# Two reads per round of maxima, the third score tile behind the exponent tiles, and work pieces, stores and loads laid anew

### What is the reference?

```python
q = split_heads(hidden_states @ w_q, 20)
k = split_heads(text @ w_k, 20)
v = split_heads(text @ w_v, 20)
out_text = merge_heads(sdpa(q, k, v))              # softmax(q k^T / 4) v
out_ip = merge_heads(sdpa(q, k_ip, v_ip, mask=ip_mask(bbox)))
out = (out_text + out_ip) @ w_out + b_out + residual
```

### What was edited?

A round of three maximum tiles is read in two instructions, the first over two banks and the second over one, each with a semaphore of its own. TensorE makes the first two tiles of a round ahead of the exponent tiles and the third behind them, where it waits for the earlier third read. The maxima run three visits ahead instead of two, the row of negated maxima is made at visit 14 instead of 15, and the order of heads within a key tile is (2, 0, 3, 1). The pieces of other work are laid out anew: K pieces of group 0 come first, the Q and K pieces of group 1 come ahead of its output tiles, and nine V tiles are made a batch early instead of eight. SyncE issues a group's pack behind the loads of K and Q, and in group 1 the output stores and the pack behind the store of K. The context of the next batch is loaded in two sets of chunks, each behind the K piece that read the same columns last.

```diff
@@ -36,7 +36,7 @@
 ROWS = STACK + PARTS
 SIDES = 2
 SIDE = 128 // SIDES
-HEADS_IN_TURN = (0, 2, 1, 3)
+HEADS_IN_TURN = (2, 0, 3, 1)
 RING = 3
 EXPS = FULL * GH + GH // 2
 BLOCKS = (0, 0, 1)
@@ -48,7 +48,7 @@
 BANKS = 3
 VISITS = FULL * GH // BANKS + 1
 ROUNDS = VISITS
-LEAD = 2
+LEAD = 3
 CHUNKS = FULL // 4
 WIDE = 512
 PAIRS = GH // SIDES * QT
@@ -58,9 +58,9 @@
 SCALE = float(DH) ** -0.5
 NEG = -10000.0
 GRID_W, GRID_H = 32, 16
-V_EARLY = 8
+V_EARLY = 9
 PV_AT = {0: FULL, 2: 0, 3: 1, 4: 2, 6: 3, 7: 4, 8: 5, 10: 6, 11: 7, 12: 8, 14: 9, 15: 10, 16: 11}
-NEG_AT = 15
+NEG_AT = 14
 
 
 def work_plan(first, last):
@@ -76,22 +76,21 @@
         assert at == total
 
     put(0, ("Q", 2), 3, (0, 3))
-    put(0, ("V", 8), 4, (1, 4))
-    put(0, ("V", 9), 4, (2, 2), (3, 2))
-    put(0, ("V", 10), 4, (4, 2), (5, 2))
-    put(0, ("V", 11), 4, (6, 2), (7, 2))
-    put(0, ("V", 12), 4, (8, 1), (9, 3))
-    put(0, ("K", 3, 0), 4, (10, 1), (11, 1), (12, 2))
-    put(0, ("K", 3, 1), 4, (13, 3), (14, 1))
+    put(0, ("K", 3, 0), 4, (1, 3), (2, 1))
+    put(0, ("K", 3, 1), 4, (3, 1), (4, 1), (5, 2))
+    put(0, ("V", 9), 4, (6, 1), (7, 1), (8, 2))
+    put(0, ("V", 10), 4, (9, 3), (10, 1))
+    put(0, ("V", 11), 4, (11, 2), (12, 2))
+    put(0, ("V", 12), 4, (13, 4))
     put(0, ("IP", 2), 1, (16, 1))
+    put(1, ("Q", 3), 3, (0, 3))
+    put(1, ("K", 4, 0), 4, (1, 3), (2, 1))
+    put(1, ("K", 4, 1), 4, (3, 1), (4, 1), (5, 2))
     if not first:
-        put(1, ("OUT", 0), 4, (0, 1), (1, 3))
-        put(1, ("OUT", 1), 4, (2, 1), (3, 1), (4, 2))
-        put(1, ("OUT", 2), 4, (5, 4))
-        put(1, ("OUT", 3), 4, (6, 1), (7, 1), (8, 2))
-    put(1, ("Q", 3), 3, (9, 3))
-    put(1, ("K", 4, 0), 4, (10, 1), (11, 1), (12, 2))
-    put(1, ("K", 4, 1), 4, (13, 3), (14, 1))
+        put(1, ("OUT", 0), 4, (6, 2), (7, 2))
+        put(1, ("OUT", 1), 4, (8, 1), (9, 3))
+        put(1, ("OUT", 2), 4, (10, 2), (11, 2))
+        put(1, ("OUT", 3), 4, (12, 1), (13, 3))
     put(1, ("IP", 3), 1, (16, 1))
     put(2, ("Q", 4), 3, (0, 3))
     put(2, ("IP", 4), 1, (1, 1))
...
@@ -130,7 +130,7 @@
 
 
 SPLITS = tuple((("Q", g + 2), ("K", g + 3, 0), ("K", g + 3, 1)) for g in range(NG))
-SCALE_AT = (1, 0, 1, 1, 1)
+SCALE_AT = (2, 2, 1, 1, 1)
 INVERT_AT = 2
 
 
@@ -155,7 +155,7 @@
 PRO_PLAN += [(("Q", 0), (0, 3, 3), 0), (("KIP",), ALL, 0), (("IP", 0), ALL, 0), (("K", 1, 0), ALL, 0), (("K", 1, 1), ALL, 0)]
 PRO_PLAN += [(("Q", 1), (0, 3, 3), 0), (("IP", 1), ALL, 0), (("VIP",), ALL, 0)]
 PRO_PLAN += [(p, half, 1) for p in [("V", t) for t in range(4)] + [("K", 2, 0), ("K", 2, 1), ("V", 4), ("V", 5)] for half in HALVES]
-PRO_PLAN += [(("V", 6), ALL, 1), (("NEG", 0), ALL, 0), (("V", 7), ALL, 2)]
+PRO_PLAN += [(("V", 6), ALL, 1), (("NEG", 0), ALL, 0), (("V", 7), ALL, 2), (("V", 8), ALL, 1)]
 assert sum(n for _, _, n in PRO_PLAN) == ROUNDS + LEAD
 PRO = [piece for piece, turn, _ in PRO_PLAN if begins(turn)]
 PRO_ORDER = {p: n for n, p in enumerate(PRO)}
...
@@ -434,26 +435,26 @@
                 for g in range(NG):
                     group_no = b * NG + g
                     if g == 0 and not first:
+                        if b > 1:
+                            sp.wait_ge(out_stored, (b - 1) * QT * 16)
                         sp.dma_start(xres[:, :, :], x[b - 1].rearrange("(t p) d -> p t d", p=128))\
                           .then_inc(residual_loaded, 16)
                     if group_no:
                         normalise(group_no - 1)
-                    if g == 1:
-                        if not first:
-                            for t in range(QT):
-                                store_out(b - 1, t, number(("OUT", t)))
-                        pack(group_no - 1, 0, None if first else number(("OUT", QT - 1)))
-                    elif group_no:
-                        pack(group_no - 1, (g - 1) % NG, None)
                     if group_no + 2 < B * NG:
                         slot_free(group_no + 2)
                         load_k(group_no + 2)
                         store_q(group_no + 2)
                         load_q(group_no + 2)
-                    if g == 2 and not first:
-                        sp.wait_ge(out_stored, b * QT * 16)
+                    if group_no and g != 1:
+                        pack(group_no - 1, (g - 1) % NG, None)
                     if group_no + 3 < B * NG:
                         store_k(group_no + 3)
+                    if g == 1:
+                        pack(group_no - 1, 0, None if first else number(("OUT", QT - 1)))
+                        if not first:
+                            for t in range(QT):
+                                store_out(b - 1, t, number(("OUT", t)))
 
             batches(body)
             end = len(PRO) + FIRST_WORK + (B - 2) * LOOP_WORK + len(work_order(False, True))
@@ -551,7 +552,7 @@
                     ip_piece(piece[1], number(("Q", piece[1])), b + (2 if piece[1] >= NG else 1))
                 elif kind == "V":
                     if piece[1] == 0 and begins(turn):
-                        pe.wait_ge(ctx_next_loaded, (b + 1) * CT * 16)
+                        pe.wait_ge(ctx_next_loaded, (b + 1) * 2 * CT * 16)
                     v_piece(piece[1], range(turn[0], turn[1]))
                 elif kind == "OUT":
                     if piece[1] == 0 and begins(turn):
@@ -593,6 +594,11 @@
                 if taken > 0:
                     pe.wait_ge(max_taken, taken)
 
+            def begin_third(n, r):
+                taken = n * (ROUNDS - 1) + r - 1 if n else r - 2
+                if taken > 0:
+                    pe.wait_ge(max_third_taken, taken)
+
             def max_tile(n, r, k):
 
                 i, slot = (r - 1) * BANKS + k, n % RING
@@ -621,8 +627,12 @@
                 if r == 0:
                     max_rest(n)
                 else:
-                    for k in range(BANKS):
+                    for k in range(BANKS - 1):
                         max_tile(n, r, k)
+
+            def max_third(n, r):
+                begin_third(n, r)
+                max_tile(n, r, BANKS - 1)
 
             def exp_tile(n, at):
 
@@ -707,6 +717,8 @@
                 for _ in range(beside):
                     r = next(rounds)
                     max_round(r // ROUNDS, r % ROUNDS)
+                    if r % ROUNDS:
+                        max_third(r // ROUNDS, r % ROUNDS)
 
             def body(b, first, last):
                 plan = work_plan(first, last)
@@ -720,8 +732,11 @@
                             pe.wait_ge(neg_loaded, (group_no + 1) * 32)
                         for at in tiles_at(v):
                             exp_tile(group_no, at)
-                        if n is not None and r == 0:
-                            max_round(n, r)
+                        if n is not None:
+                            if r:
+                                max_third(n, r)
+                            else:
+                                max_round(n, r)
 
                         if v == NEG_AT and group_no + 1 < B * NG:
                             pe.wait_ge(work_empty, work_number(b, ("NEG", g + 1), first, last))
...
@@ -892,21 +908,26 @@
                 last.then_inc(work_empty, 1)
 
             def take_max(n, r):
-                dve.wait_ge(max_scores, n * EXPS + SIDES + r * BANKS)
+
+                count = n * EXPS + SIDES + r * BANKS
                 if r == 0:
-                    out_at = tile_max[:, :, CHUNKS, :].rearrange("p q s -> p s q")
-                    scores = max_bank[:, 0:SIDES, :].rearrange("p s (q k) -> p s q k", k=TAIL)
-                else:
-                    i = (r - 1) * BANKS
-                    flat = tile_max[:, i // (SIDES * CHUNKS), :, :].rearrange("p k s -> p (k s)")
-                    out_at = flat[:, i % (SIDES * CHUNKS):i % (SIDES * CHUNKS) + BANKS]
-                    scores = round_place(n, r)[:, :, :]
-                nc.vector.reduce_max(out_at, scores, AX.X).then_inc(max_taken, 1)
+                    dve.wait_ge(max_scores, count)
+                    nc.vector.reduce_max(tile_max[:, :, CHUNKS, :].rearrange("p q s -> p s q"),
+                                         max_bank[:, 0:SIDES, :].rearrange("p s (q k) -> p s q k", k=TAIL), AX.X).then_inc(max_taken, 1)
+                    return
+                i, place = (r - 1) * BANKS, round_place(n, r)
+                flat = tile_max[:, i // (SIDES * CHUNKS), :, :].rearrange("p k s -> p (k s)")
+                at = i % (SIDES * CHUNKS)
+                dve.wait_ge(max_scores, count - 1)
+                nc.vector.reduce_max(flat[:, at:at + 2], place[:, 0:2, :], AX.X).then_inc(max_taken, 1)
+                dve.wait_ge(max_scores, count)
+                nc.vector.reduce_max(flat[:, at + 2:at + 3], place[:, 2, :], AX.X).then_inc(max_third_taken, 1)
 
             def negative_parts(group_no):
 
                 parts = neg_parts[:, :].rearrange("p (s a m) -> p s a m", s=SIDES, a=PARTS)
                 dve.wait_ge(max_taken, (group_no + 1) * ROUNDS)
```

(31 more changed lines are left out.)

### What does the profiler show before the change?

How to read it: one execution, slowest core, us unless ns; L and a number is a source line. 1 busy time by engine, 2 the same in 40 slices (tenths; PEclk the granted TensorE clock), 3 DMA queues, 4 the chain that set the end, 5 groups by cost and what they waited for, 6 DMA issues and landing times.

```text
span 2130.7 us, 42231 instructions
## 1 busy us (share of the span) xinstructions
PE 1921.7 (90%) x17944; PEld 755.6 (35%) x17944; DVE 1291.3 (61%) x1025; ACT 1203.1 (56%) x2364; POOL 301.9 (14%) x356
## 2 busy tenths in 40 slices
PE   6888999979999799988999789998999989999777
PEld 2333333323333234333333333333333333343222
DVE  5665665646656566556666476565665656656650
ACT  0265666646655466555666466554665546665564
POOL 4001111121101111111110111102110121111000
PEclk9998999989999899999999899998999989999897
DMA  8405344254433533344333533335344253334201
GB/s 223 78 22 130 65 78 79 64 135 69 73 76 63 139 69 77 65 111 105 62 73 66 129 73 66 75 69 138 61 83 80 61 140 71 68 73 88 46 9 40
DMA packets 93229, 175.56 MB, mean 82 GB/s; under 512 B 37937, under 2 KB 62386, under 8 KB 89202
## 3 DMA queue, kind: packets, MB, share of 16 engines
q1 hardware_dynamic: 86066, 144.55, 34.5%
q0 software_dynamic: 5536, 27.67, 3.8%
q10 hardware_dynamic: 1440, 0.66, 0.1%
HBM read 117.75 MB, written 48.82 MB: 78 GB/s over the span
## 4 chain that ended last, share of the span: by engine, by line
PE 60%; DVE 22%; DMA 9%; SPq 4%; issue 3%; ACT 2%; ACTq 1%; POOLq 0%; POOL 0%
DVE tile_max L904 19%; PE max_bank L602 17%; PE pv_bank L654 14%; PE work_bank L480 7%; PE work_bank L513 7%; PE exp_bank L638 6%; DMA q_stack<-neg_rows 4%; PE work_bank L491 2%; PE work_bank L529 2%; DMA scratch_q<-q_parts 2%; DMA q_stack<-scratch_q 2%; PE max_bank L613 1%; ACT probs L815 1%; SPq L364 1%; SPq L367 1%
## 5 line engine op out<-in xcount | busy, mean ns | idle before, releaser
L904 DVE TENSOR_REDUCE tile_max<-max_bank 128x3 f32<-128x1536 f32 (+1 forms) x672 | 1159.6, 1726 | 726.0 <-PE max_bank L602 625.4
L815 ACT ACTIVATE probs<-exp_bank 128x512 f32<-128x512 f32 x1920 | 1007.7, 598 | 560.6 <-PE exp_bank L638 559.1
L602 PE MATMUL max_bank<-k_stack,q_stack 48*128 48x512 f32 x1896 | 471.6, 471 | 97.4 <-DVE tile_max L904 82.3
L654 PE MATMUL pv_bank<-probs,v_ones 128*17 128x512 f32 x3840 | 536.7, 622 | 0.0
L638 PE MATMUL exp_bank<-q_stack,k_stack 50*128 50x512 f32 x1920 | 425.3, 410 | 28.2 <-DMA q_stack<-neg_rows 26.8
L602 PEld LDWEIGHTS max_bank<-k_stack,q_stack 48*128 48x128 f32 x1896 | 191.2, 188 | 488.2 <-DVE tile_max L904 446.7
L638 PEld LDWEIGHTS exp_bank<-q_stack,k_stack 50*128 50x128 f32 x1920 | 244.5, 190 | 98.3 <-DMA q_stack<-neg_rows 35.4
L480 PE MATMUL work_bank<-ctxt,wk 128*32 128x400 f32 x2560 | 262.2, 513 | 14.3 <-DMA ctxt<-in_ctx_t 11.2
L513 PE MATMUL work_bank<-wv,ctxt 128*32 128x320 f32 x3072 | 247.6, 438 | 0.8 <-ACT vip L755 0.5
L1049 POOL TENSOR_TENSOR k_parts<-k_full,zero 128x400 fp32r<-128x400 f32 x80 | 68.2, 852 | 759.8 <-ACT k_full L755 754.7
L513 PEld LDWEIGHTS work_bank<-wv,ctxt 128*32 128x32 f32 x3072 | 91.3, 110 | 155.0 <-issue 86.8
(11 more groups left out here) (90 smaller groups left out, 675.5 us busy)
## 6 DMA issues: line engine op xcount, KB each, us to landing
k_stack<-scratch_k SPq DMA_DIRECT2D x240, 200.0 KB, 6.0
scratch_k<-k_parts SPq DMA_DIRECT2D x80, 400.0 KB, 4.7
ctxt<-in_ctx_t POOLq DMA_DIRECT2D x28, 800.0 KB, 9.5
q_stack<-scratch_q SPq DMA_DIRECT2D x240, 64.0 KB, 2.3
scratch_q<-q_parts SPq DMA_DIRECT2D x80, 128.0 KB, 6.6
r_wide<-scratch_r SPq DMA_DIRECT2D x40, 256.0 KB
o_t<-o_sum SPq DMA_DIRECT2D x160, 32.0 KB, 2.0
xres<-in_x SPq DMA_DIRECT2D x8, 640.0 KB, 6.7
```

The costliest lines, as they stand in the source:

```text
L602: nc.tensor.matmul(round_place(n, r)[:, k, :], exact(q_stack[stack, slot, c, t * 128:(t + 1) * 128]), exact(k_stack[stack, slot, c, chunk ...
L654: last = nc.tensor.matmul(pv_bank[h * 32:h * 32 + VW, :], v_ones[:, v_slot(b, kt), head * VW:(head + 1) * VW], p, start=(kt == 0), stop=(k ...
L815: nc.scalar.activation(dst, exp_bank[:, at % BANKS, :], ACT.Exp, scale=SCALE).then_inc(probs_ready, 1)
L904: nc.vector.reduce_max(out_at, scores, AX.X).then_inc(max_taken, 1)
```

### What were the times without the change?

| | before |
|---|---|
| median of three timed runs | 2131.28 us |
| profiled execution, its own time | 2132.55 us |
| its span | 2130.7 us |
| mean granted TensorE clock | 0.952 |
| TensorE matmuls busy | 1921.7 us (90%) |
| VectorE busy | 1291.3 us (61%) |
| ScalarE busy | 1203.1 us (56%) |
| GpSimd busy | 301.9 us (14%) |
| reads of the maxima, busy and mean of one | 1159.6 us, 1726 ns |
| idle before them | 726.0 us |

### Did it help?

Faster: a run takes 7.0% less time than it did.

The kernel after takes 1982.6 us (median of four runs, 1970.3 to 1989.3); the kernel before takes 2127.8 us in the same comparison. The ratio is 0.930, with a 95% interval of 0.922 to 0.938: some 145 us less. The prediction was 1950 us in a range of 1905 to 2015.

A forecast was written before the change was run, and what follows sets the result against it. The prediction took TensorE, 90% busy, to bound the kernel. Savings of 75 (loop), 45 (q stack), 25 (negated maxima) and 38 (clock) sum to 183 us of 2131, giving 1948, stated as 1950 us, range 1905 to 2015.

The forecast's parts named there:

- the loop: Light visits: TensorE and VectorE alternate in 2.58 us rounds; splitting the read takes away 75 of 82 us of waits.
- the negated maxima: TensorE's 26.8 us of waits on the row of negated maxima: maxima ending a visit earlier save 25 us.
- The step on the q stack: Group 1: earlier query piece, later stores and context load from visit 2 save 45 of 49.5 us of waits.
- The cost of the second read: VectorE's maxima: two reads take about 1.85 us together against 1.77; busy time rises some 40 us, off the path.
- way to no gain: Context load still delays K and q stacks, third tile closes a 2.65 us loop: about 2140 us; chance 0.01 slower.
- The clock: Behind each of seven q stack stalls, lower granted clock loses about 5.5 us; 38 us saved in all.
- TensorE's own work would not grow: TensorE's matmuls: work stays the same, as the new head order keeps neighbouring tiles on opposite row halves.

### Why was the prediction right, and where it was wrong?

The change took the kernel from 2128 to 1983 us, 145 us less; 1950 was forecast, 183 us less. The direction and the range held, and the loop and the negated maxima went as said. The step on the q stack failed, and with it the size of the gain in clock.

**The main cause has two parts of like size.** The first is that VectorE's read of a round and its three tiles no longer form a closed loop of 1.77 + 0.04 + 0.74 + 0.02 = 2.58 us in light visits. With the two reads and the third tile behind the exponent tiles put alone into the kernel before, it took 2049.8 us instead of 2133.4, 84 us less. The second is that the pieces, stores and loads lie earlier and the maxima run a visit further ahead, so that TensorE waits less at group and batch boundaries. With only this part, one read of three banks kept, the kernel took 2045.7 us, 88 us less: TensorE's wait on the maxima fell from 82.3 to 55.4 us, on the q stack from 49.5 to 25.8, and on the negated rows from 26.8 to nothing that is listed. Together they gave 145 us. Which piece of the second part (plan, lead, order of stores and loads) gave how much is not shown.

**The loop, forecast as 75 us of waits taken away: right in kind, close in size.** TensorE's wait on the maxima went from 82.3 to 16.6 us, 66 us. The listed wait undercounted its worth, however: the two reads alone brought 84 us while that wait fell by only 49.5. By windows of 10 us about 20 us of the rest is clock that was no longer lost, and some 9 us must have been counted as busy: a light visit with one turn of a V piece holds 2.43 us of work in the kernel after, and one in the loop took 2.58 before, so short waits can hide in the modelled ends of the matmuls. That is argued from the sums; no row shows these 9 us. The cost of the second read was forecast well: 1.225 + 0.681 = 1.906 us for 1.85, VectorE busy 42 us more for 40, while its share of the chain that ended last fell from 22% to 6%.

**The negated maxima, forecast as 25 us: right.** The wait of 26.8 us is gone from the list; the maxima end a visit earlier and so does the chain that makes the row. It was still 24.4 us with the two reads alone, at a lead of two visits, and gone with one read at a lead of three.

**The q stack, forecast as 45 of 49.5 us: this step failed.** It said that the context load, begun at visit 2 of group 1 instead of visit 14, would no longer hit the q stack. The wait fell by 23 us, to 26.5. The stall only moved up the same chain: in the kernel before the store took 7.5 us at one boundary and the load behind it, with the context beside it, 7.1; in the kernel after, at one boundary again, the store takes 17.8 and the load 2.2. The new order issues the load of K, then the store of the q parts, then the load of the q stack, and the context's 3.28 MB pass beside that store, which took 17.8 to 19.5 us at the seven boundaries. During the store the DMA engines gave most of their time to the context, as the DMA view of the kernel after shows for the 19 us from 1105 us (packets, MB, share of the 16 engines' time):

```profile
q0 software_dynamic: 847, 3.06, 62.3%
q1 hardware_dynamic: 701, 1.05, 29.1%
```

With the context loads left out the kernel took 1928.6 us and the wait was 1.1 us; with them issued once the q store had landed, nothing left out, it took 1930.6 us and the wait was 6.0 us. The prediction had named this collision only as its way to no gain, and had not followed the query through both of its transfers. The Trainium skill, "DMA: Bandwidth & Descriptors", section "Issuing engines are not separate DMA queues", says that transfers started by different engines end up on the same 16 DMA engines and interleave; the trace agrees, with a GpSimd queue's load stretching a SyncE queue's store from 7.5 to 17.8 us.

**The clock, forecast as 38 us (seven times 5.5): mis-sized, for the same reason.** The mechanism is there: after each stall TensorE is granted about half its clock (0.55 and 0.54 in the two windows of 7.5 us behind the stall at 1120 us, with 14.5 us of work in them), which is the 1.2 GHz level. But the stalls stayed, so their aftermath stayed. By windows the loss fell from 65 to 47 us, 18 us. Without the stalls it is 19 us with the context left out and 15 us with the context behind the q store. So a stall of some 4 us costs its length once and rather more than that again in half-clock work: of the 52 us that moving the context load gives back, 20.5 are the wait at the q stack and 32 the clock. The price of 5.5 us a stall took the whole windows; by TensorE's busy time in them it is 0.50 x 5.94 + 0.23 x 7.5 = 4.7 us. Yet the total was not too high: without the stalls 15 to 19 us remain of the 65 lost before, so 46 to 50 us hung on them and on the other waits that went.

**The forecast that TensorE's own work would not grow: right, but its reason was loose.** It said that the new head order keeps neighbouring tiles on opposite halves of the array's rows. The six score tiles of a visit (48 or 50 rows each) lie on halves 0, 1, 1, 0, 1, 0 (in every other visit the mirror of it), so the second and third share one. What counts is that they run in pairs in program order, first with second, third with fourth, fifth with sixth, and that the two of a pair differ. With the old head order (0, 2, 1, 3) put back they lie on 0, 1, 0, 1, 0, 0; the last two no longer pair, the six tiles take 1.13 instead of 0.90 us, and the kernel took 2055.1 us: half of the gain is gone. The order only makes up for the lead, which went from two visits to three: at a lead of two, with the two reads alone, the old order paired as well (0.90 us, TensorE busy 1893.3 us). The Trainium skill, "TensorE: Matmul & The Clock Gate", section "Part 3: Packing small matmuls — row/col tiling", has matmuls start and end strictly in program order and overlap across row groups; by that rule the order alone decides the pairs, and the trace agrees at 0.23 us per broken pair.

**The sum.** Forecast 75 + 45 + 25 + 38 = 183. Found in the listed waits and the clock estimate 66 + 23 + 27 + 18 = 134, which leaves some 11 us of the 145, of the size of the 9 us that the busy rows seem to have hidden with the two reads alone. The miss of 38 us is the one collision, in its two terms, a shortfall of 22 us at the stack and 20 us of clock, with small differences elsewhere. Still open is why the two halves together gave less than 84 + 88 us. The difference, some 25 us, is no clearer than its intervals. In the profiled executions it is 85 + 82 - 153 = 14 us, of which 10 are clock and 4 idle time over the whole span (lost to the clock: 77 us before, 57 with the two reads alone, 62 with the rest alone, 52 with both), so the stalls that remain, with their half clock, are the likely place.

### What carries over to other kernels?

When one engine reads a whole round and the other waits for that whole read, split the read so that the next round can start on the first part, and place the last tile behind unrelated work; then write out the row halves of the small tiles in program order, and check that the pairs still differ: a lead changed by one visit would have broken them here. When a bulk load is moved away from a critical transfer, follow every transfer of that operand, the store as well as the load, and let the bulk load wait. Here it was enough to wait for the store; the load behind it still took 6.2 us at one boundary, and waiting for that too was not tried. Price a stall with the clock behind it: here that more than doubled it (20.5 us of wait, 32 of clock).

### What did the runs show that had not been expected?

A store of two times 128 KB took 7.5 us at a batch boundary of the kernel before, and 17.8 us beside 3.28 MB from another queue. The same 3.28 MB, sent once the store had landed (all DMA then moved 234 to 374 GB/s), left TensorE at full clock.

A kernel with 97 us more TensorE busy time (the old head order) was only 72 us slower. It came later to the batch boundaries and waited 8.6 instead of 26.5 us on the q stack; over the whole span its idle time was 26 us less and its loss to the clock 13 us less. The cost of extra work and the cost of waits can't be added when the extra work lies ahead of the wait.

One read of three banks takes 1.77 us, of two banks 1.225, of one bank 0.681. The step per bank is 0.54 us, so each instruction carries about 0.14 us beyond its elements (0.681 - 0.544), which is what splitting the read costs.
